# Attention with a routed expert layer on one core: a new order of the middle and the tail, four gelu buffers, nested block branches

### Which function is being tuned?

```python
q = (query @ Wq + bq).reshape(B, Nq, H, D).transpose(0, 2, 1, 3)
k = (key_value @ Wk + bk).reshape(B, Nkv, H, D).transpose(0, 2, 1, 3)
v = (key_value @ Wv + bv).reshape(B, Nkv, H, D).transpose(0, 2, 1, 3)
attn = jnp.clip(jnp.einsum('bhqd,bhkd->bhqk', q, k) * scale, -CLAMP, CLAMP)
attn = jax.nn.softmax(attn, axis=-1)
x = jnp.einsum('bhqk,bhkd->bqhd', attn, v).reshape(B, Nq, Cq) @ Wo + bo
...
expert_idx = jnp.argmax(router_probs, axis=-1)
for e in range(NUM_EXPERTS):
    h = jax.nn.gelu(x_flat @ w1[e] + b1[e], approximate=False)
    y = h @ w2[e] + b2[e]
    sel = expert_idx == e
    out = out + jnp.where(sel, expert_w, 0.0)[:, None] * y
...
x = x + jnp.tanh(g_xattn[0]) * attention(_layernorm(x), ctx_768)
x = x + jnp.tanh(g_ffn[0]) * experts(_layernorm(x))
```

### Which lines change?

The words get a new order. The copies of q on ScalarE (qc), the copy of the product with v (oc) and the first eight matmuls of that product (ph) become words of their own, and warming matmuls are spread anew. Tally and check stand earlier. The word first is cut into three, one for each block's weights. Six one-hot operations of the early slots move from VectorE to GpSimd. The gelu rows lie in four buffers in the space of the probabilities, and the four chunks of a block's first product lie two to a bank. Blocks from the ninth on stand in pairs, each pair nested in the branch of the pair before it.

```diff
@@ -71,19 +71,23 @@
 
 NAMES_OF = {"w": "warm", "c": "ctxT", "x": "xT", "k": "k", "l": "k2", "q": "q", "kT": "kT", "qT": "qT", "kL": "kLT", "v": "v",
             "f": "fold0", "lf": "left", "g": "fold1", "n": "norm1", "m": "max", "sh": "shift", "sp": "spread", "s": "score", "pv": "pv",
-            "tu": "turn", "ba": "back", "ou": "out", "st": "stat", "ro": "route", "no": "norm", "wt": "weight", "er": "early", "rk": "rank", "sl": "slots", "fi": "first", "pl": "places", "la": "lanes", "in": "inverse", "ta": "tally", "ch": "check"}
+            "tu": "turn", "ba": "back", "ou": "out", "st": "stat", "ro": "route", "no": "norm", "wt": "weight", "er": "early", "rk": "rank", "sl": "slots", "fi": "first", "pl": "places", "la": "lanes", "in": "inverse", "ta": "tally", "ch": "check",
+            "qc": "qcopy", "ph": "pvleft", "oc": "ocopy"}
 ORDER = """
-w0.11 c0 k0 l0 w1.2 x0 q0 kT0 lf0 w0.8 qT0 kL0
-m0.0 m0.1 m0.2 kT1 m0.3 m0.4 q1 m0.5 m0.6 f0 m0.7 v0 m0.8 qT1 m0.9 n0 m1.0 m1.1 sh0
-s0.0 s0.1 m1.2 s0.2 s0.3 x1 m1.3 s0.4 s0.5 m1.4 s0.6 s0.7 q2 m1.5 s0.8 s0.9 m1.6 s0.10 s0.11 m1.7
-s0.12 s0.13 qT2 m1.8 s0.14 s0.15 m1.9 pv0.0 s0.16 s0.17 m2.0 m2.1 sh1 s0.18 s0.19
-s1.0 s1.1 m2.2 s1.2 s1.3 sp1 pv0.1 m2.3 tu0.0 s1.4 s1.5 q3 m2.4 s1.6 s1.7 m2.5 tu0.1 g0 s1.8 s1.9 m2.6 s1.10 s1.11 m2.7
-qT3 s1.12 s1.13 m2.8 s1.14 s1.15 m2.9 pv1.0 s1.16 s1.17 m3.0 m3.1 sh2 s1.18 s1.19
-s2.0 s2.1 m3.2 s2.2 s2.3 sp2 pv1.1 m3.3 tu1.0 s2.4 s2.5 m3.4 s2.6 s2.7 m3.5 tu1.1 s2.8 s2.9 m3.6 ba0 s2.10 s2.11 m3.7
-s2.12 s2.13 m3.8 s2.14 s2.15 m3.9 pv2.0 s2.16 s2.17 sh3 s2.18 s2.19
-s3.0 s3.1 s3.2 s3.3 sp3 ou0 pv2.1 st0 s3.4 s3.5 ba1 s3.6 s3.7 tu2.0 s3.8 s3.9 ou1 s3.10 s3.11 st1 tu2.1 s3.12 s3.13
-s3.14 s3.15 ba2 pv3.0 ro0 s3.16 s3.17 s3.18 s3.19 ou2 st2 tu3.0 ro1 pv3.1 no0 tu3.1 ba3 er0 wt0 ou3 ro2 st3
-rk0 w1.5 sl0 no1 pl0 wt1 la0 in0 w2.6 ta3 fi0 ch3 w3.11
+w0.11 c0 k0 l0 w1.2 x0 q0 qc0 kT0 lf0 w0.8 qT0 kL0 m0.0 m0.1 kT1
+m0.2 f0 m0.3 m0.4 q1 qc1 m0.5 m0.6 m0.7 v0 m0.8 qT1 m0.9 w0.3 m1.0 sh0
+n0 m1.1 w0.3 s0.0 m1.2 s0.1 s0.2 s0.3 w0.2 m1.3 x1 s0.4 s0.5 s0.6 m1.4 s0.7
+q2 m1.5 s0.8 s0.9 s0.10 qc2 m1.6 s0.11 s0.12 s0.13 s0.14 m1.7 w0.4 qT2 m1.8 s0.15
+m1.9 ph0.0 pv0.0 oc0.0 m2.0 sh1 s0.16 s0.17 m2.1 s0.18 m2.2 sp1 s0.19 s1.0 tu0.0 s1.1
+s1.2 m2.3 ph0.1 s1.3 m2.4 s1.4 s1.5 s1.6 s1.7 q3 g0 m2.5 qc3 pv0.1 oc0.1 s1.8
+s1.9 m2.6 s1.10 s1.11 qT3 m2.7 s1.12 tu0.1 s1.13 ph1.0 m2.8 m2.9 s1.14 s1.15 pv1.0 m3.0
+oc1.0 m3.1 s1.16 sh2 s1.17 m3.2 s1.18 sp2 s1.19 tu1.0 s2.0 s2.1 s2.2 m3.3 s2.3 s2.4
+m3.4 ph1.1 s2.5 s2.6 s2.7 m3.5 s2.8 pv1.1 m3.6 oc1.1 ba0 s2.9 s2.10 s2.11 tu1.1 s2.12
+s2.13 m3.7 s2.14 s2.15 m3.8 ph2.0 m3.9 pv2.0 s2.16 oc2.0 s2.17 sh3 sp3 s2.18 s2.19 ou0
+s3.0 s3.1 s3.2 ba1 ph2.1 st0 s3.3 s3.4 s3.5 s3.6 pv2.1 oc2.1 s3.7 tu2.0 s3.8 s3.9
+s3.10 tu2.1 s3.11 s3.12 s3.13 s3.14 ou1 s3.15 ph3.0 s3.16 ba2 s3.17 ro0 pv3.0 oc3.0 s3.18
+st1 s3.19 ou2 st2 tu3.0 ro1 ph3.1 pv3.1 oc3.1 tu3.1 no0 ba3 er0 ta3 wt0 ou3
+w1.3 ro2 st3 no1 rk0 sl0 pl0 ch3 wt1 la0 in0 w2.4 w3.2 fi0 fi1 fi2
...
-        w1c, hT = old[:, 0:4 * FF].rearrange("p (s f) -> p s f", s=4), old[:, 4 * FF:6 * FF].rearrange("p (s f) -> p s f", s=2)
+        w1c = old[:, 0:4 * FF].rearrange("p (s f) -> p s f", s=4)
...
+        hT = pt[:].rearrange("p n c q -> p (n c q)")[:, 0:4 * FF].rearrange("p (s f) -> p s f", s=4)
...
-        def for_block(eng, used, i, work):
-
-            if i < T:
-                work(i)
-            elif i < NBLK:
-                with eng.If(used > i):
-                    work(i)
+        def chunk(i, c):
+
+            at = 512 * (c // 2) + P * (c % 2)
+            return pa[i % 2][:, at:at + P]
...
-                elif kind == "q":
+                elif kind == "qcopy":
...
-                elif kind == "pv":
+                elif kind == "ocopy":
...
             def gelu(i):
                 act.wait_ge(b1c_ready, i + 1)
-                if i >= 2:
-                    act.wait_ge(y_ps, i - 1)
+                if i >= 4:
+                    act.wait_ge(y_ps, i - 3)
                 for c in range(FC):
-                    act.wait_ge(h_ps, FC * i + c + 1)
-                    nc.scalar.activation(hT[:, i % 2, c * P:(c + 1) * P], pa[i % 2][:, c * P:(c + 1) * P], ACT.Gelu,
+                    act.wait_ge(h_ps, FC * i + 2 * (c // 2) + 2)
+                    nc.scalar.activation(hT[:, i % 4, c * P:(c + 1) * P], chunk(i, c), ACT.Gelu,
                                          bias=b1c[:, i % 4, c:c + 1]).then_inc(hidden_ready, 1)
 
-            used = None
             copy_turned(0)
             copy_turned(1)
-            for i in range(NBLK):
-                if i + 2 == T:
-                    used = blocks_used(act)
-                for_block(act, used, i + 2, copy_turned)
-                for_block(act, used, i, gelu)
+            for i in range(T - 2):
+                copy_turned(i + 2)
+                gelu(i)
+            used = blocks_used(act)
+            for i in range(T - 2, T):
+                with act.If(used > T):
+                    copy_turned(i + 2)
+                gelu(i)
+
+            def pair(i):
+
+                for j in range(i, min(i + 2, NBLK)):
+                    if j + 2 < NBLK:
+                        with act.If(used > i + 2):
+                            copy_turned(j + 2)
+                    gelu(j)
+                if i + 2 < NBLK:
+                    with act.If(used > i + 2):
+                        pair(i + 2)
+
+            with act.If(used > T):
+                pair(T)
...
-            for r in range(len(NT)):
-                inverse_std2(r, 0)
+            def early_lanes(n):
+
+                pool.wait_ge(lo_ready, n + 1)
+                for t in range(TE):
+                    nc.gpsimd.tensor_scalar(olo[:, t, :], iob[:], lo[:, t:t + 1], None, ALU.is_equal).then_inc(olo_ready, 1)
+
+            inverse_std2(0, 0)
+            early_lanes(0)
+            inverse_std2(1, 0)
...
-            for i in range(NBLK):
-                for_block(pool, used, i, scatter)
-                for_block(pool, used, i + AHEAD, gather)
+            for i in range(T):
+                scatter(i)
+                if AHEAD + 2 * i < NBLK:
+                    with pool.If(used > AHEAD + 2 * i):
+                        for j in range(AHEAD + 2 * i, min(AHEAD + 2 * i + 2, NBLK)):
+                            gather(j)
+            with ExitStack() as nest:
+                for a_ in range(T, NBLK, 2):
+                    nest.enter_context(pool.If(used > a_))
+                    for i in range(a_, min(a_ + 2, NBLK)):
+                        scatter(i)
...
-                link(nc.vector.scalar_tensor_tensor(lo[:, 0:TE], hs[:, 0:TE], -float(P), slot[:, 0:TE], ALU.mult, ALU.add))
-                for t in range(TE):
-                    nc.vector.tensor_scalar(olo[:, t, :], iob[:], lo[:, t:t + 1], None, ALU.is_equal).then_inc(olo_ready, 1)
+                nc.vector.scalar_tensor_tensor(lo[:, 0:TE], hs[:, 0:TE], -float(P), slot[:, 0:TE], ALU.mult, ALU.add
+                                               ).then_inc(lo_ready, 1)
...
-                    for i in range(AT_ONCE):
-                        load_expert(i)
-                        weights(i)
-                        nc.vector.tensor_copy(b2c[:, i, :], b2[:].rearrange("p e c -> p (e c)")[:, bass.ds(ex[i] * C, C)]
-                                              ).then_inc(b2c_ready, 1)
+                    load_expert(u)
+                    weights(u)
+                    nc.vector.tensor_copy(b2c[:, u, :], b2[:].rearrange("p e c -> p (e c)")[:, bass.ds(ex[u] * C, C)]
...
+            for i in range(T - AT_ONCE):
                 load_expert(i + AT_ONCE)
-                for_block(dve, used, i + AT_ONCE, weights)
+                weights(i + AT_ONCE)
                 if i >= 1:
-                    for_block(dve, used, i - 1, finish)
-                for_block(dve, used, i, weighted_bias)
+                    finish(i - 1)
+                weighted_bias(i)
+            used = blocks_used(dve)
+            for i in range(T - AT_ONCE, T - 1):
+                load_expert(i + AT_ONCE)
+                with dve.If(used > T):
+                    weights(i + AT_ONCE)
+                finish(i - 1)
+                weighted_bias(i)
+
+            def last_two(i):
+
+                finish(i)
+                if i + 1 < NBLK:
+                    weighted_bias(i + 1)
+                    finish(i + 1)
+
+            def pair(i):
+
+                for j in (i, i + 1):
+                    if j + 2 < NBLK:
+                        load_expert(j + 2)
+                        with dve.If(used > i + 2):
+                            weights(j + 2)
+                    finish(j - 2)
+                    weighted_bias(j - 1)
+                if i + 2 < NBLK:
+                    with dve.If(used <= i + 2):
+                        last_two(i)
+                    with dve.If(used > i + 2):
+                        pair(i + 2)
+                else:
+                    last_two(i)
+
```

(108 more changed lines are left out.)

### What does the profiler show before the change?

One profiled execution on the slowest core, in us unless ns is written; L12 is line 12 of the kernel. 1 busy time (PEld: TensorE's weight loads), 2 busy tenths in 40 slices (PEclk: granted clock), 3 DMA queues, 4 the chain that ended last, 5 costly groups with the idle time before them and its releaser, 6 DMA issues.

```text
span 131.6 us, 3003 instructions
## 1 busy us (share of the span) xinstructions
PE 99.1 (75%) x923; PEld 71.1 (54%) x923; DVE 82.4 (63%) x272; ACT 71.2 (54%) x179; POOL 52.1 (40%) x117
## 2 busy tenths in 40 slices
PE   6969897497789997997979427294865997499550
PEld 2346675366656774664646222141665996499440
DVE  5689999968867995795676688664033333453310
ACT  2274656887795779567664292900507333647300
POOL 6399991392000120000000705038753568364532
PEclk9999999959999999999999975569999599999955
DMA  3658999400000000000000004404440212110000
GB/s 86 177 152 234 344 335 324 107 0 5 0 0 7 0 0 0 5 0 0 5 0 0 2 0 147 160 27 96 119 113 13 66 51 69 41 37 27 22 25 9
DMA packets 10152, 9.22 MB, mean 70 GB/s; under 512 B 1576, under 2 KB 8460, under 8 KB 10132
## 3 DMA queue, kind: packets, MB, share of 16 engines
q1 hardware_dynamic: 8822, 6.71, 17.4%
q0 software_dynamic: 960, 2.15, 6.3%
q10 hardware_dynamic: 350, 0.12, 0.4%
HBM read 7.37 MB, written 1.87 MB: 70 GB/s over the span
## 4 chain that ended last, share of the span: by engine, by line
PE 54%; DVE 18%; ACT 15%; issue 8%; POOL 2%; ACTq 0%; another core or an unknown queue 0%; POOLq 0%; DVEq 0%
PE wide L1508 10%; PE ring L1517 8%; PE pv L1172 5%; PE wide L1172 4%; PE pv L1366 4%; DVE max_main L985 4%; PE ring L1321 3%; PE wide L1345 3%; ACT q_stack_T L449 3%; PE wide L1296 3%; PE pv L1362 3%; ACT q_stack L561 3%; ACT probs_T L495 2%; PE ring L1500 2%; DVE q_stack L967 1%
## 5 line engine op out<-in xcount | busy, mean ns | idle before, releaser
L985 DVE TENSOR_REDUCE max_main<-ring 128x4 f32<-128x512 f32 x32 | 20.7, 683 | 6.0 <-PE ring L1321 5.8
L728 POOL DMA_INDIRECT out_x<-q_stack,scatter_index x12 | 12.6, 1053 | 13.5 <-DVE q_stack L1154 10.7
L1508 PE MATMUL wide<-gathered_T,q_stack 128*128 128x128 f32 x96 | 13.9, 291 | 4.9 <-ACT q_stack L561 4.7
L1345 PE MATMUL wide<-q_stack_T,k_stack_T 128*128 128x256 bf16 x64 | 13.6, 280 | 2.8 <-ACT q_stack_T L459 2.1
L1517 PE MATMUL ring<-w,q_stack 128*128 x96 | 14.5, 299 | 1.6 <-ACT q_stack L561 0.8
L723 POOL DMA_INDIRECT q_stack_T<-rows,gather_index x12 | 12.4, 1031 | 8.2 <-DVE scatter_index L854 4.8
L1508 PEld LDWEIGHTS wide<-gathered_T,q_stack 128*128 128x128 f32 x96 | 12.5, 203 | 5.8 <-issue 5.3
L561 ACT ACTIVATE q_stack<-wide,b_of_block 128x128 f32<-128x128 f32 x48 | 13.7, 379 | 1.5 <-issue 1.5
L1154 DVE SCALAR_TENSOR_TENSOR q_stack<-ring,q_stack_T,q_stack 128x128 f32<-128x128 f32 x12 | 4.2, 350 | 15.9 <-PE ring L1517 10.6
L1517 PEld LDWEIGHTS ring<-w,q_stack 128*128 128x128 f32 x96 | 12.9, 209 | 2.1 <-issue 2.0
L1321 PE MATMUL ring<-k_stack_T,q_stack_T 96*128 96x256 bf16 x64 | 12.1, 281 | 2.4 <-DVE max_main L985 1.0
(11 more groups left out here) (241 smaller groups left out, 209.1 us busy)
## 6 DMA issues: line engine op xcount, KB each, us to landing
w<-in_L_ffn_w SPq DMA_DIRECT2D x2, 1024.0 KB, 8.6
w<-in_L_ffn_w SPq DMA_DIRECT2D x8, 256.0 KB, 7.7
rows<-row SPq DMA_DIRECT2D x1, 792.0 KB, 5.6
x_sb<-in_x SPq DMA_DIRECT2D x2, 256.0 KB, 3.7
b<-in_L_ffn_b SPq DMA_DIRECT2D x1, 512.0 KB, 4.3
rows<-row SPq DMA_DIRECT2D x1, 264.0 KB, 2.2
q_stack_T<-rows,gather_index POOLq DMA_INDIRECT x12, 3.0
out_x<-q_stack,scatter_index POOLq DMA_INDIRECT x12
```

The source lines that it names most:

```text
L728: nc.gpsimd.indirect_dma_start(ov, bass.IndirectOffsetOnAxis(ap=si[:, i:i + 1], axis=0), yo[:, i % 4, :], None, bounds_check=T * P - 1, oo ...
L985: nc.vector.tensor_reduce(mm[:, t, 4 * part:4 * part + 4], bank[:].rearrange("p (h k) -> p h k", k=P), AX.X, ALU.max).then_inc(ring_free, 1)
L1345: last = nc.tensor.matmul(o, kT[:, b, h, :], qT[:, h // 2, uq], start=True, stop=True)
L1508: nc.tensor.matmul(pa[i % 2][:, c * P:(c + 1) * P], w1c[:, i % 4, c * P:(c + 1) * P], xgT[:, i % 2], start=True, stop=True).then_inc(h_ps, 1)
```

### How long did it take before?

| What | Value |
| --- | --- |
| time, median of three | 132.94 us |
| profiled execution | 133.31 us, span 131.6 us |
| TensorE busy | 99.1 us (75%) |
| VectorE busy | 82.4 us (63%) |
| ScalarE busy | 71.2 us (54%) |
| GpSimd busy | 52.1 us (40%) |
| granted TensorE clock, mean | 0.912 |
| first turn of a gathered block | 92.03 us |

### What was predicted before the run?

Bounds: TensorE in the attention middle, VectorE's routing chain, twelve blocks at 2.0 us of TensorE plus waits. 132.94 less 1.0, 0.8, 3.0, 1.5 and 0.3 gives 126.3; with 1.5 given back, 127.8 us, range 124.5 to 132.0.

### What happened to the run time?

Run time went down by 3.3%.

After the change the kernel takes 130.54 us (median of ten runs, 127.61 to 132.33) against 133.11 us before (median of ten, 131.94 to 136.16). The ratio is 0.9665 with a 95% interval of 0.9595 to 0.9734; it is formed from undisturbed runs alone, which is why it is lower than the ratio of the two medians. The profiled execution took 131.71 us, longer than eight of the ten; its span is 129.9 us where it was 131.6 us. So its trace can account for 1.7 us, where the medians differ by 2.6 us and the ratio stands for 4.5 us.

A forecast was written before the change was run, and what follows sets the result against it.

The forecast's parts named there:

- The term for the middle: Attention middle on TensorE: the new order mostly recovers gaps such as 1.71 us before the transposes at 33.79 us; 1 us.
- Routing: Routing chain on VectorE: six one-hot operations, 1.06 us in the chain, leave for GpSimd; 0.8 us gained.
- The blocks: Twelve expert blocks: 24 us of TensorE work in near 35 us, about 11 us waits; 3 us and 1.5 us gained.
- reading the flag earlier, with the clock: Start of the expert blocks: with tally and check ahead, ScalarE and TensorE branch while waiting anyway; 3 us including the clock.
- buffers and branches: Expert blocks: four gelu buffers and fewer nested branches after block 8 shorten stalls near 110 and 114 us and later; 1.5 us.
- The step that failed: Expert blocks: engines wait from branching behind the odd flag; GpSimd's indirect issues, near 1.3 us apart, do not bind.
- The clock: Expert blocks, 100 to 105 us: TensorE's granted clock 0.66 there, its recovery counted within the 3 us for the early flag.
- The other side: Nested bodies repeat code, each new branch stalls engines as the odd branch does, middle loses 2 us: 135.5 us; slower 0.08.
- a net 1.2 of give-backs: Blocks: 1.5 us given back for VectorE's stall behind its branch, against 0.3 us of block time hidden at the end.

### Why was the prediction right on the time and wrong on where it comes from?

**The main cause of the measured gain is the new order of the middle,** the attention steps between the first q and the output projection of the third unit. With the old middle put back into the change the time was 133.46 us, ratio 0.9886 (0.9829 to 0.9944), against 0.9665 (0.9595 to 0.9734) for the whole change: two thirds of the gain were gone, 2.9 us by the ratios. With the new middle alone in the old kernel VectorE needed 71.19 us from its first operation on q to the indices of the gathers, with the whole change 71.37 us, and before 75.08 us. The gaps of TensorE closed: 7.74 us busy of 10 between 30 and 40 us became 9.49, and 8.23 us of 10 between 60 and 70 us became 9.79.

**The term for the middle, 1 us, was mis-sized; in like traces it measured 2 to 2.5 us.** The prediction read one stretch, 40 to 60 us, where TensorE was already busy 18.97 of 20 us, and took it for the whole. The gaps stood before and behind it, 2.3 us in 30 to 40 us and 1.8 us in 60 to 70 us. The traces of before and after differ by more, 3.71 us, but not all of that is the order's. The kernel before ran TensorE at a granted clock of 0.66 from 25 to 30 us; the run with the old middle in the change, which had 1.00 there and the same words, was 0.70 us ahead at the third unit's q and 0.78 us at the indices. And the trace of the change has a late first q (13.00 us instead of 10.80), which costs the indices only 1.2 to 1.5 us (84.37 us, against 82.88 to 83.14 us in three traces with a first q near 11 us), so the stretch counted from the first q looks shorter than it is. With clock and start alike, the indices come at 85.10 us with the old middle and at 82.88 to 83.14 us with the new one.

**Routing: 0.8 us was forecast, and nothing came.** Six one-hot operations of 1.06 us did leave VectorE (GpSimd needs 3.52 us for them, off the path). But tally's two operations, 0.28 and 0.29 us, moved into the same place, and VectorE then waits 0.66 us for ScalarE's exponentials. With tally taken out of that place again, the wait was 1.19 us. From the one-hots of the second routing step to unit 3's output row it was 4.36 us before (73.55 to 77.91), 4.39 us after (71.84 to 76.23) and 4.39 us without tally there (71.67 to 76.06). So it is the exponentials that set this stretch: an operation was taken off an engine whose next step waited for another one.

**The blocks: 4.5 us was forecast (3 for reading the flag earlier, with the clock, and 1.5 for buffers and branches), and nothing came in the traces.** From the indices to the last scatter it is 42.22 us before and 42.08 us after. The flag did come early, at 80.86 us instead of 90.35, and so did the fourth block (block 3, counted from 0): its copy at 94.41 us instead of 98.73, its product at 96.71 us instead of 100.19. But that this was the flag's doing is not shown: with the new middle alone, where the flag still comes at 88.75 us, the copy stood at 94.62 us and the product at 96.32 us. The step that failed is the cause of the waits. The prediction put them down to branching behind the flag and said that GpSimd's indirect issues do not bind. With the whole general path left out, VectorE's wait fell from 4.02 to 1.08 us, and the ratio, 0.9696 (0.9620 to 0.9772), was no better than that of the change. With the check put back late the same stretch took 41.8 us, with the old blocks put back 42.9 us, with the new middle alone, whose blocks are those of before, 41.4 us (84.24 to 125.62). So four buffers and nested branches show no gain in the traces; by the ratio with the old blocks, 0.9739 (0.9668 to 0.9811), a gain of about 1 us is not excluded.

**What holds the blocks is GpSimd's indirect DMAs.** With the gathers replaced by plain DMAs on another queue, the kernel took 120.02 us, ratio 0.9020 (0.8918 to 0.9122). With twelve indirect gathers added back into a buffer that nobody reads it took 130.31 us, ratio 0.9700 (0.9616 to 0.9783). So it is neither the arrival of the data nor a dependence on it: while GpSimd issues one indirect DMA behind the other, TensorE's results are seen late by the engines that wait for them. From the indices to the last scatter the three took 42.1, 31.8 and 40.4 us. The change has such a run from 98.85 to 107.94 us, seven issues about 1.3 us apart. The semaphore updates in its trace, set beside the matmuls in order of time, show what the matmul records do not:

```
what                                    matmuls recorded     update seen at
second product of block 2                99.99 to 101.14      102.36
second product of block 3               101.98 to 103.04      108.93
second product of block 4               104.85 to 106.00      109.22
first product of block 5, chunks        101.09 to 102.15      103.13 104.59 106.01 107.44
first product of block 6, chunks         103.87 to 105.00     109.00 109.05 109.09 109.13
GpSimd issues begin at                  102.83 104.28 105.61 106.92, the last ends at 107.94
```

In the last 5 us of the run one update comes per issue, each 0.3 to 0.5 us behind the start of one; 1 us after the run the rest comes at once, 0.04 us apart. The matmuls were recorded as done up to 5.9 us before. With the plain gathers, from 86 to 94 us, before the first scatter, every update came 0.01 to 0.02 us after the recorded end; when three scatters followed one another (94.55 to 98.56 us), updates came up to about 1.6 us late there too. The Trainium skill, in Perfetto Trace Analysis, section Tensor Engine Instruction, says that a matmul's recorded end is computed and that its semaphore is updated only once PSUM has acknowledged the write; the trace agrees that the two can lie apart, 103.04 and 108.93 us. Whether the issue work itself or the traffic of the indirect transfers delays the updates was not separated.

In the kernel before this was there already: ScalarE's copy at 98.73 us, whose lateness the prediction gave to the branch, came 1.1 us after the eighth gather ended (97.61 us). In the change the fourth block is earlier and the eighth (block 7) is not: ScalarE copies that one at 108.98 us, where it was 109.08 us. The gathers from the ninth on now stand two behind each scatter, and seven issues follow one another without a gap. The pairs alone are not the cause: with the new middle alone there is one gather behind each scatter, still six issues follow without a gap (98.76 to 106.58 us), and the copy of the eighth block comes at 107.37 us, after 3.81 us idle.

**The clock.** The forecast counted on losing the slow stretch at 100 to 105 us (granted clock 0.66). It did go to 1.00, but after 105 to 110 us, with TensorE busy for 1.30 of 5 us, the granted clock was 0.50 from 110 to 115 us, the lower of the two levels, and from 90 to 95 us it was 0.71, where it had been 1.00. The slow stretches moved and did not go.

**The other side** named repeated code, new branches and a loss in the middle as the way to 135.5 us. The middle gained, and with the old branches put back the blocks took 42.9 us, no less than the 42.08 us with the new ones. VectorE's wait at the flag's branch was 4.02 us, against 5.24 before. The Trainium skill, in Runtime: NRT & Kernel Launch, section Instruction fetch mechanics, says that a taken branch to code outside the fetched window waits for a fetch; the run without the general path agrees, with 1.08 us in place of 4.02, but VectorE finished the first block no earlier for it (13.4 us after the indices, 13.2 with the branch).

**Why the range held all the same.** The terms, 1.0 and 0.8 and 4.5 less a net 1.2 of give-backs, came to 5.1 us; measured are 2.6 us by the medians and 4.5 us by the ratio. Two terms that came to nothing were partly covered by one that was over twice its size, and that the time fell into the range is luck as far as the blocks go. About a third of the gain by the ratio, 1.1%, was still there with the old middle put back (interval 0.6 to 1.7%), and no trace shows where: there the indices were 0.78 us earlier than before, which goes with the clock, and the blocks took 42.7 us. That part stays open.

### What carries over to other kernels?

Read the busy share of the critical engine in every stretch of a stage, not in the one where it is highest: the gaps beside it are what a new order wins. Where two engines go on at the same moment after a wait for TensorE whose matmuls ended long before, look at what GpSimd is doing; indirect DMAs issued back to back can hold up engines that need none of their data, here by 9 to 10 us for twelve gathers. The plain gathers were a probe, since they leave out the sorting of the tokens; but where a transfer needs no index, put it on another queue. When two traces are compared leg by leg, look first at the granted clock and at the start of both. Before taking an operation off an engine, look for the next wait on that engine.

### What did the hardware show that was not expected?

TensorE's semaphore updates came up to 5.9 us after the recorded end of their matmuls while indirect DMAs were issued on GpSimd, about one per issue (1.4 us), while after plain gathers of as many rows, issued by SyncE, they came 0.01 to 0.02 us after it, as long as no scatter was issued.

The start of the kernel varies. In the profiled run of the change VectorE's pair of casts at 8.82 us took 2.10 us instead of 0.38, and the first q came 2.2 us late. The casts lie across three memsets of GpSimd and end with them; in the kernel before, in the second fence, they were done before the first memset began:

```profile
8.82 2.10 DVE L956 CAST k_stack<-k_rest 128x128 bf16<-128x128 f32 x2
8.90 0.52 POOL L647 MEMSET q_stack<- 128x512 bf16 x1
9.37 0.95 POOL L648 MEMSET k_left_stack_T<- 128x1024 f32 x1
10.26 0.52 POOL L649 MEMSET shift_parts<- 128x512 f32 x1
```

```profile
8.51 0.38 DVE L915 CAST k_stack<-k_rest 128x128 bf16<-128x128 f32 x2
8.98 0.52 POOL L620 MEMSET q_stack<- 128x512 bf16 x1
```

In the run with the middle alone the casts took 1.99 us, from 8.99 us, with the first memset at 8.96; with the old blocks 0.90 us, the first memset at 9.05; and in the five other experiments, where they began at 8.56 to 8.62 us, 0.39 to 0.40 us. The words up to there are the same in all of them, so this is not the new order's doing; it takes 1.2 to 1.5 us from the gain in the profiled pair, counted at the gather indices. That the casts wait for the memsets is read from these traces; no run moved the memsets.
